# Two transformer blocks on one core: loops of four groups written out, and four steps of the order moved

### What is the reference?

```python
# block 0: 16 heads of 64
x = attn(ln(x), ln(x)) @ Wo1 + bo1 + x               # self-attention       (stage A)
x = attn(ln(x), context) @ Wo2 + bo2 + x             # cross-attention      (stage B)
a, gate = split(ln(x) @ Wp + bp)                     # 256 -> 2 x 1024
x = (a * gelu(gate)) @ Wf + bf + x                   # gated feed-forward   (stage C)
# block 1: 16 heads of 16
y = attn(x @ Wq + bq, context) @ Wo + bo             # narrow attention     (stage D)
h = gelu(ln(y) @ W1 + b1)                            # 256 -> 1024
x = x + (y + h @ W2 + b2)                            # feed-forward         (stage E)
# attn: softmax(q k^T * scale) v, head by head
```

### Which lines change?

- **Loops.** All `Fori` loops of A, C, D and E become Python loops, that is, the code is written out four times. What prepared a group 4 or a batch 16 is left out: in A and in C/E the layer norm of the group after the last and its turn (in C/E also the product), in D the last group's token turns and norms, the last batch's queries, new values, second key product, and the context turns and loads for batches that don't exist. SyncE's last wait in D becomes `x_done`, GpSimd's count of updates.
- **B.** `wol` is subtracted on VectorE, after the first `pt_evac`. In step 2 TensorE turns the context ahead of the new values and the second half's turn, and ScalarE does `act_hi` ahead of `values_out`.
- **C and E.** The output's turn of group g and VectorE's addition move behind the product (g+1, 1) of the next group; ScalarE's first `round_hidden` of the next group comes ahead of the evacuation of yT; xT is split at j = HT // 2 + 1 in place of + 2.
- **D.** Values wait for `pt_act` at i in place of i + 1. The reciprocal sums are widened by a `tensor_tensor` with ones in place of a `tensor_copy`.

```diff
@@ self_attention: GpSimd (ACT, DVE and PE alike)
-            with pool.Fori(0, NG) as g:
-                ln.pool_rstd(nc, pool, k, g + 1)
-                ln.split(nc.gpsimd, k, g + 1)
+            for g in range(NG):
+                if g < NG - 1:
+                    ln.pool_rstd(nc, pool, k, g + 1)
+                    ln.split(nc.gpsimd, k, g + 1)
@@ cross_attention: GpSimd
-            pool.wait_ge(wo_hi, 1)
-            nc.gpsimd.tensor_tensor(wol[:, :, :], wo_raw, f32(woh[:, :, :]), ALU.subtract).then_inc(wo_lo, 1)
@@ ScalarE
-                            values_out(6 * t + 4, 1, 1, BK[1])
                             if not end:
                                 cx.act_hi(nc, act, t + 1, (b + 1) % 2, (BK[2], BK[3]))
+                            values_out(6 * t + 4, 1, 1, BK[1])
@@ VectorE
                         pt_evac(i)
+                        if i == 0:
+                            dve.wait_ge(wo_hi, 1)
+                            nc.vector.tensor_tensor(wol[:, :, :], wo_raw, f32(woh[:, :, :]), ALU.subtract
+                                                    ).then_inc(wo_lo, 1)
@@ TensorE
                         turn(i, 0)
                         if m == 1:
                             keys(par, kc, ku + 1, BK[1])
+                        if m == 2 and not end:
+                            pe.wait_ge(exp_done, 4 * i + 4)
+                            cx.pe_turn(nc, pe, k, t + 1, (BK[2], BK[3]))
                         if m == 0:
                             new_values(c, 0, 2, BK[1])
                         if m == 2:
                             new_values(c, 1, 1, BK[1])
                         if m == 3 and not end:
                             new_values(1 - c, 0, 0, BK[1])
-                        if m == 2 and not end:
-                            pe.wait_ge(exp_done, 4 * i + 4)
-                            cx.pe_turn(nc, pe, k, t + 1, (BK[2], BK[3]))
@@ feed_forward: ScalarE after
+            for g in range(NG):
+                for j in range(HT):
+                    if j:
                         round_hidden(g, j)
+                    if j < HT - 1:
+                        hidden(g, j + 1)
+                    elif g < NG - 1:
+                        hidden(g + 1, 0)
+                    if j == HT // 2 + 1 and g < NG - 1:
+                        ln.act_full(nc, act, g + 1, TB)
+                        for t in range(KT):
+                            act.wait_ge(ln.full_done, (g + 1) * KT + t + 1)
...
+                            nc.scalar.activation(hi[(g + 1) % 2][:, t, :], ln.yf[:, t, :], ACT.Copy
+                                                 ).then_inc(ln.hi_done, 1)
+                if g < NG - 1:
+                    round_hidden(g + 1, 0)
+                act.wait_ge(y_mm, (g + 1) * HT)
...
+                for m in range(KT):
+                    nc.scalar.activation(yT[:, m, :], YB[m][:, 0:GT], ACT.Identity, bias=bf[:, m:m + 1]
+                                         ).then_inc(yT_done, 1)
@@ VectorE after: x_update(g - 1) at j == 0, behind hidden(g, 1); xT lo at j == HT // 2 + 1
@@ TensorE after
+            for g in range(NG):
+                for j in range(HT):
...
+                    if j < HT - 1:
+                        product(g, j + 1)
+                    elif g < NG - 1:
+                        pe.wait_ge(ln.lo_done, (g + 2) * KT)
+                        product(g + 1, 0)
+                    if j == 0 and g:
+                        output_turn(g - 1)
...
+                    output(g, j)
+                    if j == HT // 2 and g < NG - 1:
...
+                        ln.pe_turn(nc, pe, k, g + 1, TB)
+            output_turn(NG - 1)
@@ narrow_attention: SyncE
-            for n in range(2):
-                sp.wait_ge(c_turned, NS * (B + n))
-                load_context(sp, k.ctx_raw, a["ctx_768"], 0, c_loaded)
-            sp.wait_ge(c_turned, NS * (B + 2))
-            sp.wait_ge(ln.lo_done, (NG + 1) * KT)
+            sp.wait_ge(x_done, B + 1)
@@ VectorE
-                nc.vector.tensor_copy(rce[:, :, :], rc[:, :].unsqueeze(2).to_broadcast([N, H, 32])).then_inc(rce_done, 1)
+                nc.vector.tensor_tensor(rce[:, :, :], rc[:, :].unsqueeze(2).to_broadcast([N, H, 32]),
+                                        k.ones[0:N, :].unsqueeze(2).to_broadcast([N, H, 32]), ALU.mult).then_inc(rce_done, 1)
@@ TensorE (conditions t < B - 1, t < B - 2 and g < NG - 1 at the steps left out, on every engine)
-                        pe.wait_ge(pt_act, i + 1)
+                        pe.wait_ge(pt_act, max(i, 1))
                         values(odd if m >= 2 else 1 - odd, (m - 2) % 4, m % 2)
```

More of the change, by code:

```diff
@@ L558, in _ @@
             pe.wait_ge(init, 4)
-            with pe.Fori(0, NG) as g:
+            for g in range(NG):
                 first = g * STEPS
@@ L1242, in _ @@
             ln.pool_rstd(nc, pool, k, 0)
-            with pool.Fori(0, NG) as g:
-                ln.pool_rstd(nc, pool, k, g + 1)
+            for g in range(1, NG):
+                ln.pool_rstd(nc, pool, k, g)
         @block.scalar
@@ L1257, in hidden @@
             def hidden(g, j):
-                act.wait_ge(g_mm, g * HT + j + 1)
-                if not (isinstance(g, int) and j == 0):
-                    act.wait_ge(h_done if gated else hl_done, g * HT + j - 1)
+                n = g * HT + j
+                act.wait_ge(g_mm, n + 1)
+                if n > 1:
+                    act.wait_ge(h_done if gated else hl_done, n - 1)
                 nc.scalar.activation(gl[:, j % 2, :], GBK[j % 2][:, 0:GT], ACT.Gelu,
@@ L1264, in round_hidden @@
             def round_hidden(g, j):
-                act.wait_ge(y_mm, g * HT + j - 1 if j > 1 else g * HT)
-                act.wait_ge(h_done if gated else gelu_done, g * HT + j + 1)
+                n = g * HT + j
+                if n > 1:
+                    act.wait_ge(y_mm, n - 1)
+                act.wait_ge(h_done if gated else gelu_done, n + 1)
                 nc.scalar.activation(ph[:, j % 2, :], pf[:, j % 2, :], ACT.Copy).then_inc(hh_done, 1)
             hidden(0, 0)
[L1271 to L1274, removed]
+            round_hidden(0, 0)
@@ L1275, in _ @@
+            for g in range(NG):
+                for j in range(HT):
+                    if j:
                         round_hidden(g, j)
[L1276 to L1284, removed]
-                                act.wait_ge(g_mm, g * HT)
-                                nc.scalar.activation(hi[1 - odd][:, t, :], ln.yf[:, t, :], ACT.Copy
-                                                     ).then_inc(ln.hi_done, 1)
@@ L1322, in rest @@
                                         ).then_inc(hl_done, 1)
-            hidden(0, 0)
[L1325 to L1351, removed]
@@ L1353, in _ @@
+            x_update(NG - 1)
         @block.tensor
@@ L1356, in _, with product @@
             pe.wait_ge(ln.lo_done, KT)
-            def product(g, j, odd):
-                first = isinstance(g, int) and j == 0
+            def product(g, j):
+                n = g * HT + j
                 for bank, at, used, done in ((AB, 128 * j, h_done, a_mm), (GBK, NW - FF + 128 * j, gelu_done, g_mm)):
@@ new lines, in _ @@
+            pe.wait_ge(w_lo, len(parts) // 2)
+            product(0, 0)
+            for g in range(NG):
+                for j in range(HT):
+                    if g == 0 and j == HT // 2 - 1:
+                        pe.wait_ge(w_lo, len(parts))
+                    if j < HT - 1:
+                        product(g, j + 1)
+                    elif g < NG - 1:
+                        pe.wait_ge(ln.lo_done, (g + 2) * KT)
+                        product(g + 1, 0)
+                    if j == 0 and g:
+                        output_turn(g - 1)
+                    if g == 0 and j == 0:
+                        pe.wait_ge(wf_lo, 1)
+                    output(g, j)
+                    if j == HT // 2 and g < NG - 1:
+                        if g:
+                            pe.wait_ge(x_done, 2 * g)
+                        ln.pe_turn(nc, pe, k, g + 1, TB)
@@ L1644, in _ @@
             nc.scalar.activation(ctx_full[:, :, 0:2 * ST], TB[:, :, 0:2 * ST], ACT.Copy).then_inc(c_out, 2)
-            with act.Fori(0, NG) as g:
+            for g in range(NG):
                 for b in range(GB):
@@ L1759, in _ @@
             nc.vector.memset(OB[:, 0:MT * N], 0.0).then_inc(init, 1)
-            with dve.Fori(0, NG) as g:
+            for g in range(NG):
                 for b in range(GB):
@@ L1902, in product @@
                     keys(odd, 1)
[L1903 removed]
+                if m == 1 and t < B - 1:
                     keys_out(pe, g, b, 1)
@@ L1946, in _ @@
                             second_turn(g, b, t, m)
+                        if b == 3 and t < B - 1:
                             if m == 0:
```

174 lines of the change are left out of this document (92 added, 82 removed).

### What did one profiled run look like?

One profiled execution on the slowest core, in us unless ns is written; L12 is line 12 of the kernel. 1 busy time (PEld: TensorE's weight loads), 2 busy tenths in 40 slices (PEclk: granted clock), 3 DMA queues, 4 the chain that ended last, 5 costly groups with the idle time before them and its releaser, 6 DMA issues. The chain is left out here.

```text
span 1582.1 us, 33295 instructions
## 1 busy us (share of the span) xinstructions
PE 1437.6 (91%) x12300; PEld 1213.0 (77%) x12300; DVE 967.0 (61%) x1819; ACT 887.2 (56%) x2456; POOL 396.8 (25%) x566
## 2 busy tenths in 40 slices
PE   5999999979999999999999969996998989898797
PEld 4787878768888888888888858885776767776686
DVE  5546473767767776777677754445665656564443
ACT  3446473656556665565565643333776767675544
POOL 2010010151211121121111000004565656564100
PEclk9999999989999999999999989997999999999899
DMA  8000000021000000000000010001000000000000
GB/s 246 4 1 0 0 0 0 1 91 32 9 8 9 16 9 9 9 9 9 8 9 9 2 48 34 0 0 32 11 15 17 16 17 16 9 16 9 1 23 24
DMA packets 25832, 30.62 MB, mean 19 GB/s; under 512 B 1442, under 2 KB 23664, under 8 KB 25456
## 3 DMA queue, kind: packets, MB, share of 16 engines
q1 hardware_dynamic: 25712, 28.91, 6.3%
HBM read 27.07 MB, written 1.84 MB: 18 GB/s over the span
## 5 line engine op out<-in xcount | busy, mean ns | idle before, releaser
L833 ACT ACTIVATE B_probs<-banks,B_neg_max 112x375 f32<-112x375 f32 x256 | 143.3, 573 | 116.8 <-DVE B_neg_max L933 116.8
L1706 DVE TENSOR_REDUCE D_neg_max<-banks 112x2 f32<-112x750 f32 x128 | 114.2, 934 | 99.3 <-PE banks L1831 98.8
L1610 ACT ACTIVATE D_probs<-banks,D_neg_max 112x375 f32<-112x375 f32 x256 | 143.2, 572 | 52.8 <-DVE D_neg_max L1706 52.8
L779 POOL TENSOR_TENSOR B_q_hi<-B_q_group,ones 128x224 fp32r<-128x224 f32 x64 | 35.9, 562 | 412.3 <-PE banks L1038 363.6
L933 DVE TENSOR_REDUCE B_neg_max<-banks 112x2 f32<-112x750 f32 x128 | 114.2, 934 | 28.7 <-PE banks L1038 27.6
L632 PE MATMUL banks<-B_ctxT,B_wk_hi 128*128 128x378 f32 x384 | 115.6, 355 | 1.6 <-issue 1.6
L941 DVE TENSOR_SCALAR B_probs<-B_probs,B_rsums 112x375 f32<-112x375 f32 x256 | 105.7, 455 | 4.5
L632 PE MATMUL banks<-B_wv_hi,B_ctxT 128*126 128x512 f32 x288 | 106.7, 424 | 0.0
L1061 PE MATMUL banks<-ident,B_probs 112*126 112x112 f32 x768 | 96.1, 261 | 8.5 <-DVE B_probs L941 7.2
L950 DVE TENSOR_TENSOR B_k_lo<-banks,B_k_hi 128x378 fp32r<-128x378 f32 x128 | 69.9, 548 | 53.9 <-ACT B_k_hi L847 53.9
L337 ACT ACTIVATE A_probs<-banks,A_neg_max 112x112 f32<-112x112 f32 x256 | 86.8, 367 | 21.8 <-DVE A_neg_max L411 20.8
(11 more groups left out here) (332 smaller groups left out, 4000.7 us busy)
## 6 DMA issues: line engine op xcount, KB each, us to landing
ctx<-in_ctx_dram SPq DMA_DIRECT2D x34, 189.0 KB
ctx<-in_ctx_dram SPq DMA_DIRECT2D x34, 92.2 KB
w_stage<-in_L_xattn_Wq_dram SPq DMA_DIRECT2D x2, 1024.0 KB, 7.8
w_stage<-in_L_xattn_Wp_dram SPq DMA_DIRECT2D x1, 2048.0 KB, 8.1
w_stage<-in_L_xattn_W_dram SPq DMA_DIRECT2D x2, 1024.0 KB, 6.4
out_dram<-x_tokens SPq DMA_DIRECT2D x4, 448.0 KB, 3.2
x_tokens<-in_x_dram SPq DMA_DIRECT2D x1, 1344.0 KB, 18.6
w_stage<-in_L_xattn_Wk_dram SPq DMA_DIRECT2D x1, 1024.0 KB, 9.6
```

The lines of the kernel that those rows point to most:

```text
L833: nc.scalar.activation(P[:, c, 0:S], SB[0:N, c, 0:S], ACT.Exp, bias=nm[:, c:c + 1], accum_out=sm[:, c:c + 1]).then_inc(exp_done, 1)
L1610: nc.scalar.activation(P[:, m % 2, j, 0:S], SB[0:N, j, 0:S], ACT.Exp, bias=nm[:, m % 2, j:j + 1], accum_out=sm[:, odd, 4 * m + j:4 * m + j ...
L1706: nc.vector.tensor_reduce(nm[:, m % 2, 2 * half:2 * half + 2], SB[0:N, 2 * half:2 * half + 2, 0:S], AX.X, ALU.max, negate=True).then_inc(m ...
```

### How fast was the old version?

| | |
|---|---|
| median of 3 runs | 1589.36 us (1586.97 to 1591.31) |
| profiled execution | 1583.89 us, its span 1582.1 us, mean granted clock 0.976 |
| busy over the span | TensorE 91%, VectorE 61%, ScalarE 56%, GpSimd 25% |
| A, 22 to 311 us | TensorE busy for 279.1 of 289.0 us, 2169 matmuls |
| B, 345 to 914 us | 555.2 of 569.0 us, 4758 matmuls |
| C, 936 to 1075 us | 128.3 of 139.0 us, 644 matmuls |
| D, 1104 to 1455 us | 320.7 of 351.0 us, 3893 matmuls; ScalarE 245.1, VectorE 217.4 |
| E, 1475 to 1582 us | 91.1 of 107.0 us, 453 matmuls |

### What was predicted before the run?

TensorE, busy 91% of the span, was taken as the bound. Terms A 0.9, B 7.0 and 3.2, C 10.0, D 24.2, E 6.1 sum to 51.4: 1583.9 less that is 1532.5, plus 5.5 to reach a median of 1538; range 1524 to 1551.

### What happened to the run time?

The edit saved 2.2% of the run time.

The changed kernel takes 1555.34 us (median of 4 runs, 1552.88 to 1556.33) against 1589.64 for the kernel before on the same chip (1586.97 to 1591.31): a ratio of 0.9783, with a 95% interval of 0.9771 to 0.9795. It is faster by 34.3 us. The forecast was 1538, its range 1524 to 1551: the sign was right, and a third of the gain is missing.

A forecast was written before the change was run, and what follows sets the result against it.

The forecast's parts named there:

- D, loop turns: D's group turns: writing out the loops removes TensorE's stops before the scores and the slow clock behind them, 11.3 us.
- D, sums widened: D's widening of the sums: a tensor_tensor replacing the copy saves 0.15 us a batch, 2.4 in all.
- The three stops: TensorE idle 2.94, 2.81 and 2.42 us before an iteration's first scores in D, put down to the loop branch.
- the second rival: D: something other than the branch holds the scores, so 11.3 us stay and the time is 1549; chance 0.08.
- the fourth rival: Written-out D, C and E starve engines of instructions, 2.7 us each time; slower, 1619 at 30 stops; chance 0.05.
- the 2.12 and 1.05: D: us lost to TensorE's lowered clock in the step after the first stop and, assumed half, after the third.
- The relaxed wait: D, before values: TensorE waits for an older ScalarE evacuation, saving 0.18 us on some 44 steps, 8 us.
- the first rival: D is set by its softmax chain and TensorE merely moves its idle time: 10.5 us less gain, 1548; chance 0.16.
- The last batch: End of D: dropping query, new-values and key products saves 5.5 us, range 3 to 8.9.
- The sum for D: All of D's terms together, gains less losses: 24.2 us off.
- The 15 gaps: B, scores of m=3: waits of 0.47 us each close when the context turn moves earlier, 7.0 us in all.
- the stall: B's start: TensorE idles 3.49 us beside GpSimd's weight subtraction; removal gives 4.9 with slow restart, 3.2 net.

The follow-up runs named there:

- the added wait: Changed kernel with GpSimd's update of x in D also waiting until VectorE has widened the next batch's sums: 1534.07 us, ratio 0.9657 to the kernel before.
- GpSimd's loop kept: Kernel before with D's loops written out on every engine except GpSimd: 1574.74 us, ratio 0.9909.
- GpSimd's alone: Kernel before with D's loop written out on GpSimd only: 1608.76 us, ratio 1.0116.

### Why was the prediction wrong?

**The step that failed: "D, loop turns", and with it "D, sums widened".** The first costed the written-out loops as the stops that they remove. It didn't ask when each engine's instructions start without the loop: GpSimd's update starts 0.12 us sooner behind VectorE's release, 0.11 ahead of the widening, and wins a race that the kernel before decided for VectorE by nothing but its loop. The second took the row of the widening, 0.43 and 0.82, as if 0.82 were the worst; the case where GpSimd comes first with a train behind it was in none of its 17 instances. But such a delay stood in the earlier trace rows, where VectorE takes 4.12 beside one long GpSimd instruction, and in the earlier trace rows, where the 4425 ns, at 21.2, lie beside one of 4.87 us (line 308, from 20.3). The form, which cost 0.8, was weighed; the order of the two starts, equal to 10 ns in the trace of before, was not looked at. None of the rivals had this. It cost 21.3 us: 1555.34 without the added wait, 1534.07 with it, which is inside the range. Of the 21.6 that D's steps lose by it in the traces, 17.5 lie in the three long steps; most of the rest is in first steps of other batches, where the widening came behind a single GpSimd instruction and took 0.97 to 1.17 in place of 0.69.

**What held, in D.** The three stops were the branch's. The trace of before says so in rows that were not read for the prediction, those of the sequencers (PEldq is TensorE's, ACTq ScalarE's). At the end of D's body (line 1933) TensorE's branch takes 3.85, 3.80 and 3.34 us in the three turns, and 0.08 the last time, when it isn't taken; the scores start 0.37 behind its end each time, and the last semaphore that they wait for had come 1.6 to 2.1 before them. TensorE's branches in A (line 559) take 0.21 to 0.24 when taken, ScalarE's in D 0.05:

```profile
L1933 PEldq COMPARE_BRANCH  x4: 76/3570/3849, 1188.7 to 1452.9; - x4
...
L559 PEldq COMPARE_BRANCH  x4: 76/214/238, 92.2 to 305.8; - x4
...
L1645 ACTq COMPARE_BRANCH  x4: 40/45/45, 1189.3 to 1453.5; - x4
```

This puts out the second rival. The runs alone would leave its table load open, as ScalarE's three loads go too when its loop is written out. With GpSimd's loop kept, D gains 11.4, where 11.3 was forecast; by its 63 steps it is 12.7, of which the six steps around the turns give 11.5. After the change no gap in D's steps that is put down to "issue" is longer than 0.4, so the fourth rival has nothing for it either. Why D's taken branch is long and A's short, no run shows: D's body has some 1946 matmuls and weight loads and A's some 1080, but none changes the length of a body alone. On the instruction queues (q8 and q14 of the page) the trace of before has no packet from 97 to 312 us, where two of A's three turns lie, and 42 in D, 1104 to 1455.

Of the 11.3, the 2.12 and 1.05 are the clock's, which the earlier trace rows has at 0.50 behind the first stop and at 0.66 behind the third; the step behind the third takes 5.76, 1.05 more than the 4.71 behind the second. With GpSimd's loop kept the clock is 1.00 from 1113 to 1450, with D's three group turns in it.

The relaxed wait gives 9.4 by the medians and 7.2 over D's steps, against 8, so the softmax chain doesn't set D as a whole (the first rival); it does set some steps, for two steps of the plain batches stay at 4.40 with either wait. The last batch gives 3.5 in its first three steps and nothing at its end, so 5.5 was too much. The sum for D was 24.2; with the added wait D takes 366.5, 23.7 less than before.

**B.** The 15 gaps closed, 0.49 in 14 steps and 0.17 in the first. At the start the stall is gone, and with it the clock of 0.54 that the trace of before has behind it (349.7 to 353); the split on VectorE costs the next step 1.0: 4.0 net for 3.2. From the first scores to the last B gains 11.0. Then 3.5 are lost behind the last scores, where TensorE waits four times for VectorE and ScalarE (1.44, 0.91, 1.04 and 1.29 us, as before within 0.01): its clock in that stretch is 0.73, where the profiled execution of before had 1.00. The two traces, 909 to 924 of before and 897 to 916 of after:

```profile
909.00:924.00 15.00, 10.30 (x108) 8.68 (x107) 6.93 (x13) 5.25 (x14) 0.00 (x0) 1.00 0.00 0
```

```profile
897.00:916.00 19.00, 14.24 (x109) 12.05 (x108) 6.96 (x14) 5.54 (x15) 0.00 (x0) 0.73 0.00 1
```

Most of that is not the change. The stretch from the last scores to C's first turn takes 19.7 us in the profiled execution of before, and as little in that of the run with B's edits undone; these two executions lay 5.5 and 4.4 us under the medians of their kernels. In the four other runs that leave B as it was (the widening in the kernel before, D's loops written out, GpSimd's kept, GpSimd's alone) it takes 22.1 to 23.1, and in all eight with B changed 23.2. So the one profiled execution of before was lucky there, which is also part of the 5.5 us by which it lay under its median; whether up to 1.1 of the 3.5 is the change, these traces don't tell. Adding all 5.5 back was a choice; the changed kernel's profiled execution lies at its median. In the terms of profiled executions the books close: 1532.5 forecast, 21.0 missing in D and 3.0 in B, 1.2 better elsewhere, 1555.3. As a median, 1555.34 is only 17.3 above the forecast, because the 5.5 went in on top.

**C and E.** 10.1 for 10.0 and 6.8 for 6.1; undone, 10.5 and 6.9. From one layer norm's turn to the next it is 31.56 for 33.97 in C and 23.39 for 24.79 in E: 2.41 and 1.40 a group, where 2.4 and 1.4 were forecast.

### What carries over to other kernels?

Writing out a loop can change when an instruction starts, here by 0.12 us on GpSimd, where a row of the sequencer between the release and the instruction went. So before it, look in the trace for pairs on two engines that start together, as VectorE and GpSimd did here: a tenth of a microsecond decided this tie, and what followed the winner set its price (0.97 to 1.17 us behind one GpSimd instruction, 4.76 behind five, for 0.69). Where the order matters, fix it with a semaphore: here one wait on an engine that is busy for a quarter of the time was worth 21 us, and the version with it and the copy, 1531.33, beats both kernels. A gap put down to "issue" may have its cause in the sequencer's rows, as D's three had in branches of 3.34 to 3.85 us. And one profiled execution's distance from the median is no constant to carry over.

### What did the runs show of the hardware that was not expected?

- GpSimd's update started 0.20 us after its release in the loop, with a sequencer row of 60 ns between the two, and 0.08 after it written out, with none.
- A VectorE copy or tensor_tensor of 112x512 that started 0.11 us behind GpSimd waited through five GpSimd instructions with inputs in SBUF, 4.50 and 4.76 us in place of 0.43 and 0.69; with memsets for the last three of them, the tensor_tensor took 2.27 and ran beside the memsets.
- TensorE's taken branch at the end of a body of some 1946 matmuls and weight loads took 3.34 to 3.85 us; that of a body of some 1080 took 0.21 to 0.24.
- The stall cost more than its length: the widening was 4.1 us late (4.76 for 0.69), the step 5.7 longer, with TensorE's granted clock at 0.57 behind it.
